# A head's output product in front of the next head's context, and the last layer's key and value products in pieces, in a four-layer attention kernel

## The edit

In the head loop the output product of head h - 1 is issued before the context of head h. Four of the twelve key products move from between the attentions into heads 14 and 15 and the end of the first one, with VectorE's two small operations for the mask row moved to head 12; the four value products are issued as one, one and two. VectorE's addition for the values goes behind the norm of the MLP; the MLP's hidden products take their banks in another order, and only the last pair waits for that addition. `NG` is 4 and `EC` is 2.

```diff
--- before.py
+++ after.py
@@ -155,7 +155,7 @@
     p += norm("b", (6, 2)) + fill('b', 3) + tokens("ao", (4, 5), "s") + norm("c", (6, 2)) + tokens("co", (4, 5), "s") + norm("d", (6, 1))
     p += mlp("m1", (2, 3, 0, 7), (4, 5), "s")
     p += norm("g", (6, 1)) + norm("h", (4, 5)) + norm("i", (2, 3))
-    p += [(f"m2h{m}", "s", pin) for m, pin in enumerate((4, 5, 2, 3))] + [(f"m2o{e}", "s", e) for e in range(EC)]
+    p += [(f"m2h{m}", "s", pin) for m, pin in enumerate((5, 2, 3, 4))] + [(f"m2o{e}", "s", e) for e in range(EC)]
     p += [("q3", "v", 7), ("k3a", "s", 4), ("k3b", "s", 5), ("v3", "v", 6), ("own", "v", 7)]
     p += [("lo", "v", 0), ("jT", "s", 5), ("m3h0", "s", 1), ("m3h1", "s", 2), ("m3o", "v", 3)]
     return p
@@ -438,8 +438,8 @@
             g.wait_ge(S("ln_rows"), TC * (LN[tag] + 1))
             g.tensor_tensor(x[:, :, :], x[:, :, :], rows2(name), ALU.add).then_inc(S("x_biased"), 1)
 
-        def pe_inner(pe, tag, wa):
-            for m in range(FC // 2):
+        def pe_inner(pe, tag, wa, pairs=range(FC // 2)):
+            for m in pairs:
                 pe_channels(pe, turns.open(pe, f"{tag}h{m}"), lambda k, e: wa[:, k, (2 * m + e) * P:(2 * m + e + 1) * P],
                             lambda k: xT[:, k, :])
 
@@ -1428,6 +1428,18 @@
                 else:
                     m.then_inc(S("l2_head"), 1)
 
+            def tail_part(n):
+
+                if a == 0:
+                    if n == 0:
+                        context_keys_ready(pe)
+                    pe_context_keys(pe, ((0, 0),) if n == 0 else ((0, 1),) if n == 1 else ((0, 2), (1, 0)))
+                    return
+                if n == 0:
+                    pe.wait_ge(S("l3_in"), 16)
+                    pe.wait_ge(S("l2_q"), H2)
+                pe_context_values(pe, ((0, 0),) if n == 0 else ((0, 1),) if n == 1 else ((1, 0), (1, 1)))
+
             pe.wait_ge(S(f"wq{a + 1}_in"), 16)
             queries(0)
             keep_awake(pe, 3, 2)
@@ -1445,14 +1457,14 @@
                     scores(h + 2)
                 if h % 2 == 1 and 3 <= h and h // 2 + 2 < H2 // 2:
                     queries(h // 2 + 2)
-                if a == 1 and h >= H2 - TC:
-
-                    pe.wait_ge(S("l3_in"), 16)
-                    pe.wait_ge(S("l2_q"), H2)
-                    pe_context_values(pe, [h - H2 + TC])
-                context(h)
+                if h == H2 - 2:
+                    tail_part(0)
+                if h == H2 - 1:
+                    tail_part(1)
                 if h:
                     output(h - 1)
+                context(h)
+            tail_part(2)
             output(H2 - 1)
 
         def act_heads(s, a):
@@ -1553,6 +1565,8 @@
                 if h % 2 == 1 and 3 <= h and h // 2 + 2 < H2 // 2:
                     queries(h // 2 + 2)
                 head_out(h)
+                if a == 0 and h == H2 - 4:
+                    dve_key_row(v)
 
         def summed_heads(v, a):
 
@@ -1602,7 +1616,7 @@
         def pe_layer2(pe):
             for a in range(2):
                 if a:
-                    pe_context_keys(pe)
+                    pe_context_keys(pe, [(g, k) for g in range(NG) for k in range(EC + 1)][4:])
                 else:
                     keep_awake(pe, 0, 3)
                 pe_norm(pe, "gh"[a])
@@ -1613,10 +1627,11 @@
             keep_awake(pe, 0, 7)
             pe_norm(pe, "i")
             keep_awake(pe, 0, 2)
-            pe.wait_ge(S("r_v"), 1)
             wait_norm_out(pe, "i")
             pe.wait_ge(S("fc_in"), 32)
-            pe_inner(pe, "m2", fc1)
+            pe_inner(pe, "m2", fc1, range(FC // 2 - 1))
+            pe.wait_ge(S("r_v"), 1)
+            pe_inner(pe, "m2", fc1, range(FC // 2 - 1, FC // 2))
             banks = [turns.open(pe, f"m2o{e}") for e in range(EC)]
             pe.wait_ge(S("x_biased"), 6)
             for e in range(EC):
@@ -1652,11 +1667,9 @@
                     dve_norm(v, "g", rows=summed_rows(v, "m1o"), x_written=rows_written(v, "m1o"))
                 dve_norm_out(v, "gh"[a], *L2_NORMS[a])
                 dve_heads(v, a)
-                if a == 0:
-                    dve_key_row(v)
-            dve_values3(v, 0, ps[:, VALUE_BANK, :])
             dve_norm(v, "i", rows=summed_heads(v, 1), x_written=heads_written(v, 1))
             dve_norm_out(v, "i", 'c_ln_mlp_scale', 'c_ln_mlp_offset')
+            dve_values3(v, 0, ps[:, VALUE_BANK, :])
 
         def pool_layer2(g):
             for a in range(2):
@@ -1671,24 +1684,27 @@
 
         VALUE_BANK = 4
 
-        def pe_context_keys(pe):
+        def context_keys_ready(pe):
             pe.wait_ge(S("kw_in"), 16)
             pe.wait_ge(S("key_row"), 2)
-            pe.wait_ge(S("l2_exp"), H2)
-            for g in range(NG):
+            pe.wait_ge(S("l2_exp"), H2 - 1)
+
+        def pe_context_keys(pe, steps):
+
+            for g, k in steps:
                 o = ps[:, g // 2, (g % 2) * T:(g % 2 + 1) * T]
-                for k in range(EC):
+                if k < EC:
                     pe.matmul(o, kw_pad[:, k, g * P:(g + 1) * P], ctxT[:, k, :], start=(k == 0), stop=False)
+                    continue
                 m = pe.matmul(o, sel_part, key_part, start=False, stop=True)
                 if g % 2 == 1:
                     m.then_inc(S("r_k_full"), 1)
 
-        def pe_context_values(pe, chunks):
-            for c in chunks:
-                for k in range(EC):
-                    m = pe.matmul(ps[:, VALUE_BANK, c * E:(c + 1) * E], ctxT[:, k, c * P:(c + 1) * P], vw3[:, k, :], start=(k == 0),
-                                  stop=(k == EC - 1))
-            if chunks[-1] == TC - 1:
+        def pe_context_values(pe, steps):
+            for c, k in steps:
+                m = pe.matmul(ps[:, VALUE_BANK, c * E:(c + 1) * E], ctxT[:, k, c * P:(c + 1) * P], vw3[:, k, :], start=(k == 0),
+                              stop=(k == EC - 1))
+            if steps[-1] == (TC - 1, EC - 1):
                 m.then_inc(S("r_v_full"), 1)
 
         def act_context_keys(s):
```

## What the kernel has to compute

```python
# layer 2; B, Q, D, H, K, F = 4, 32, 256, 16, 128, 1024: called twice, then the MLP
def _cross_attention(q_in, kv_in, wq, bq, wk, bk, wv, bv, wo, bo, bias_k, bias_v):
    qh = (q_in @ wq + bq).reshape(b, q_len, H, K)
    kh = (kv_in @ wk + bk).reshape(b, t, H, K)
    vh = (kv_in @ wv + bv).reshape(b, t, H, K)
    kh = jnp.concatenate([kh, jnp.broadcast_to(bias_k, (b, 1, H, K))], axis=1)
    vh = jnp.concatenate([vh, jnp.broadcast_to(bias_v, (b, 1, H, K))], axis=1)
    logits = jnp.einsum('bqhk,bthk->bhqt', qh, kh) / scale
    weights = jax.nn.softmax(logits, axis=-1)
    ctx = jnp.einsum('bhqt,bthk->bqhk', weights, vh).reshape(b, q_len, H * K)
    return ctx @ wo + bo
...
# layer 3; x is the context ctx_2048 here, latents the output of layer 2
h = jnp.concatenate([x, latents], axis=1)
kv = (h @ kv_w + kv_b).reshape(b, p + k_len, NH, DH, 2)
kmat, v = (kv[..., 0], kv[..., 1])
```

## The kernel as it stood

| | |
|---|---|
| time, median of 3 runs | 422.77 us (422.36 to 422.95) |
| profiled execution: its own time / span of its slowest core | 422.58 / 420.6 us |
| spans of the 8 cores | 419.1 to 420.6 us |
| granted TensorE clock | 0.992 to 0.996 of full speed |
| TensorE matmul busy | 381.7 us, 91% |
| VectorE / ScalarE / GpSimd busy | 47% / 48% / 36% |
| first attention's heads (first transposes to last output product) | about 222.5 to 279.6 us |
| second attention's heads | about 296.9 to 353.9 us |

### Profiler output for the unedited kernel

The page is one execution under the profiler, slowest core; times in us unless marked ns, Lnnn a source line. Parts: engine busy times, 40 slices in busy tenths (PEclk is TensorE's granted clock), DMA queues, the critical chain, the costliest instruction groups (busy, mean ns, idle before and its releaser), DMA issues.

```text
span 420.6 us, 6851 instructions; the slowest of 8 cores (419.1 to 420.6 us)
## 1 busy us (share of the span) xinstructions
PE 381.7 (91%) x2484; PEld 317.6 (76%) x2484; DVE 196.7 (47%) x513; ACT 202.2 (48%) x494; POOL 149.9 (36%) x186
## 2 busy tenths in 40 slices
PE   2897999998899888998999999989999998997797
PEld 2575888977678676687878989767798987885476
DVE  3339944438731497312144665533455554026510
ACT  2230425428773287814155556524565651418743
POOL 3430113635224452212145757443476744000000
PEclk9999899999899999999999999999999999999999
DMA  7995513271011020039098000018000000000000
GB/s 176 310 334 184 153 51 124 67 211 51 29 49 51 19 83 2 1 123 327 2 307 293 0 2 1 2 57 268 0 3 0 2 0 2 0 2 0 2 2 12
DMA packets 9524, 34.72 MB, mean 83 GB/s; under 512 B 1074, under 2 KB 2452, under 8 KB 7444
## 3 DMA queue, kind: packets, MB, share of 16 engines
q1 hardware_dynamic: 9492, 34.29, 25.7%
HBM read 34.16 MB, written 0.13 MB: 82 GB/s over the span
## 4 chain that ended last, share of the span: by engine, by line
PE 73%; issue 10%; DVE 7%; POOL 5%; ACT 3%; DMA 1%; SPq 0%; DVEq 0%; POOLq 0%; ACTq 0%
PE ps L389 10%; PE ps L1415 7%; PE ps L1395 6%; PE ps L1424 6%; PE ps L1377 4%; PE ps L624 4%; PE ps L366 3%; PE ps L1406 3%; PE ps L609 2%; PE ps L710 2%; POOL w_lo L591 2%; PE ps L1383 2%; PE ps L458 2%; PE ps L1630 2%; ACT kv_zone L1861 2%
## 5 line engine op out<-in xcount | busy, mean ns | idle before, releaser
L1591 POOL TENSOR_TENSOR z_a<-z_a,z_w 128x512 f32<-128x512 f32 x32 | 33.1, 1039 | 50.2 <-DVE z_w L1527 49.1
L591 POOL TENSOR_TENSOR w_lo<-z_s,w_hi 128x512 fp32r<-128x512 f32 x24 | 30.7, 1282 | 49.6 <-DVE z_a L871 26.4
L1465 ACT ACTIVATE z_a<-ps,z_w 128x257 f32<-128x257 f32 x64 | 29.8, 472 | 20.4 <-DVE z_w L1519 20.4
L1415 PE MATMUL ps<-z_a,kv_zone 128*128 128x256 f32 x128 | 34.6, 392 | 1.8 <-DVE w_lo L1539 1.6
L1474 ACT ACTIVATE z_a<-ps 128x512 f32<-128x512 f32 x32 | 19.1, 597 | 34.5 <-PE ps L1406 34.5
L1395 PE MATMUL ps<-kv_zone,z_w 128*128 128x257 f32 x128 | 33.2, 382 | 0.2
L1537 DVE TENSOR_SCALAR w_hi<-ps,cols 128x256 fp32r<-128x256 f32 x32 | 15.5, 484 | 35.1 <-PE ps L1424 34.5
L1415 PEld LDWEIGHTS ps<-z_a,kv_zone 128*128 128x128 f32 x128 | 21.8, 189 | 10.4 <-ACT z_a L1474 8.7
L1119 ACT ACTIVATE z_a<-z_a 128x256 f32<-128x256 f32 x64 | 28.3, 503 | 0.0
L1519 DVE TENSOR_REDUCE z_w<-ps 128x2 f32<-128x514 f32 x32 | 22.2, 694 | 12.0 <-PE ps L1395 12.0
L1424 PE MATMUL ps<-w_hi 128*128 128x256 f32 x64 | 23.9, 373 | 2.3 <-DVE w_lo L1539 2.3
(11 more groups left out here) (252 smaller groups left out, 935.4 us busy)
## 6 DMA issues: line engine op xcount, KB each, us to landing
z_s<-wkv_dram SPq DMA_DIRECT2D x32, 256.0 KB, 3.4
z_a<-w_dram SPq DMA_DIRECT2D x2, 1024.0 KB, 12.1
z_w<-w_dram SPq DMA_DIRECT2D x2, 1024.0 KB, 7.3
z_s<-wq_dram SPq DMA_DIRECT2D x1, 2048.0 KB, 9.4
z_a<-wo_dram SPq DMA_DIRECT2D x1, 2048.0 KB, 11.4
z_a<-wq_dram SPq DMA_DIRECT2D x1, 2048.0 KB, 9.8
z_w<-wo_dram SPq DMA_DIRECT2D x1, 2048.0 KB, 16.6
z_a<-fc_dram SPq DMA_DIRECT2D x2, 1024.0 KB, 19.9
```

Source lines behind the costliest of these rows:

```text
L591: g.tensor_tensor(w_lo[:, c], src, w_hi[:, c].bitcast(F32), ALU.subtract).then_inc(S("kv_lo"), 1)
L1415: m = pe.matmul(ps[:, 6, 0:T], vh[a][:, kc, h * D2:(h + 1) * D2], prT[h % 2][:, kc, :], start=(kc == 0), stop=(kc == 1))
L1465: m = s.activation(pr[h % 2][:, q, :], ps[:, 2 * (h % 2) + q, 0:KEYS], ACT.Exp, bias=small["neg"][h % 2][:, q:q + 1], accum_out=small["sum ...
L1591: g.tensor_tensor(part, part, wide(small["inv"][h % 2], 2, [P, TC, T]), ALU.mult).then_inc(S("l2_norm"), 1)
```

## Forecast, written ahead of the run

The prediction took TensorE to set the pace in the 32-head layer. Gains of 3.0 - 0.2 (heads) + 1.4 (heads 14, 15) + 1.8 (key products) = 6.0 us gave 416.9 us, range 415.6 to 419.3.

## Measured

New time over old: 0.9891, so faster.

The changed kernel took 417.82 us (median, 417.19 to 419.57), against 422.77 us; the ratio is 0.9891 (95% interval 0.9853 to 0.9929), or 4.6 us less (3.0 to 6.2). The profiled execution took 417.79 us, with a span of 415.8 us on its slowest core against 420.6. It is 1.1% faster (the interval leaves no room for an equal time), inside the forecast range, and by 5 us where 5.9 had been forecast.

What follows compares the result with a forecast made beforehand.

Steps and rivals of the forecast that it cites:

- The key products: Between the attentions: twelve key products take 5.29 us; four leaving gives 1.8 us, the norm being ready in about 3.4.
- Moving VectorE's value additions: Behind the norm: the value rows ended before the last output product did, so moving them gains nothing.
- The reason for the gain in the heads: Heads without a query product: context waits 0.19 us for ScalarE's copy; the output product in between removes this wait.
- The size in the ordinary heads: Eight heads in each attention (1, 2, 4, 6, 8, 10, 12, 13): 16 x 0.19 = 3.0 us, less 0.2.
- the 0.2 us taken off for this: Output product now needs VectorE's 1.17 us pair first; 1.31 us of transposes and scores just cover it; 0.2 us deducted.
- The size in heads 14 and 15: Heads without scores: from 3.08 to 1.17 + 0.71 + 0.86, or 2.74 us; 4 x 0.34 = 1.4 us gained.
- The sum: Whole kernel: 3.0 - 0.2 + 1.4 + 1.8 = 6.0 us gained, all on the path.
- The way to slower: One more 0.5 us VectorE operation before the pair: 20 heads wait 0.36 us longer, 424.4 us; chance of slower 0.03.

## Afterwards

### Why the prediction was right, and which steps of it failed

**The main cause.** The change is 5 us faster for two separate reasons. Issuing the output product ahead of the context gives about 3.05 us: with that alone the heads of each attention took 1.5 us less, and the kernel 420.4 us against 422.8. In nine heads of each attention it shortens, by 0.14 us, the handovers of a loop between TensorE and the pair of VectorE operations that splits the context; in head 1 it fills a wait of TensorE for ScalarE's copy, 0.28 us. Moving four of the twelve key products from between the attentions into the heads gives 1.80 us: with the pieces alone that stretch fell from 6.27 to 4.47 us while the heads kept their length, and the kernel took 420.5 us. The two parts add up to the 4.8 us by which the spans differ.

**The key products: right.** The forecast was that they are the only work on the path there, that the norm is ready in time, and that four of twelve are worth 1.8 us; 1.80 was measured. In the changed kernel the norm's last VectorE operation ends at 281.25 and the remaining key products at 281.64, so moving more of them could gain 0.4 us at most. The pieces vanish in TensorE's waits at the end of an attention. Moving VectorE's value additions gave nothing, as forecast: the MLP norm's transposes come 3.17 us after the last output product's end in both kernels.

**The reason for the gain in the heads: wrong, but for one head.** The prediction said that the context waits for ScalarE's copy of the probabilities, 0.19 us in a head without a query product, and that the output product in between gives the copy the time it needs. In head 1 of each attention that is so: there the copy ends 0.28 us after the pair. For the other heads the trace did name the copy as releaser too. But the context waits for two things that ended 0.04 us apart, and the other one bound: VectorE's pair of operations that splits the context of the head before. With the copy 0.06 us longer these heads stayed at 3.07 us, and only heads 0 and 1 grew, by 0.07 us together. With half of the pair left out they fell from 3.07 to 2.97 us in the old order, where the copy then bound, and from 2.94 to 2.88 us in the new order, where TensorE was then without a wait. So it was partly luck that the number came out near: the wait of 0.19 us was there, but more time for the copy is not what took 0.14 us of it away.

So in the heads from 2 on without a query product there is a loop in both orders: the pair, then one product that needs it, then the other, then the pair again, since the pair has one buffer and one bank. In the old order it goes pair, context, output product (3.07 us), in the new one pair, output product, context (2.94 us). The change did not take the loop away; it shortened its handovers. Measured in heads 14 and 15, where nothing else is in the way: from the end of the pair to the product that needs it 0.14 us before (272.38 to 272.52) and 0.05 after (274.18 to 274.23); from that product's start to the pair's first operation 1.92 us before (272.52 to 274.44) and 1.89 after (274.23 to 276.12). These are 0.12 us of the 0.14; the rest is within rounding. The second stretch hides a larger change: VectorE follows TensorE's end by 0.10 us before (274.34 to 274.44) and by 0.03 after (273.15 to 273.18), while the two products take 1.82 us before and 1.86 after. With the two waits of the context merely swapped in the old order, the pair's first and the copy's second, heads fell to 3.04 us, so 0.04 us comes from a second wait that TensorE handled after the first. In head 1, where the copy comes last, the same swap lengthened the gap behind it from 0.04 to 0.14 us. The Trainium skill (Perfetto Trace Analysis, "Identifying Dependency Chains") says that an instruction which waits on several engines may have semaphore instructions with the further conditions in front of it; the 0.04 us of the swapped waits agrees with that. Why the swap gave only 0.04 of the 0.09 us at this handover is not explained. VectorE's pair waits for both products too, and in the old order the one that ends last stands second there as well; no run swapped those two waits.

**The size in the ordinary heads: a little high.** For eight heads of each attention 0.19 us each was forecast, less 0.2 us in all, 2.8 us; 2.5 us was measured, 0.28 us in head 1 and 0.14 in each of the other seven. The prediction had seen that the output product would now wait for the pair, and held that 1.31 us of transposes and scores just cover it. The failed term is the 0.2 us taken off for this: the output product takes 0.76 instead of 0.71 us in each of the 16 heads, 0.8 us in all. The pair ends before the scores do (258.09 against 258.36 us), but TensorE wants it earlier: with half of the pair left out it loads the output product's first weights 0.38 us before the scores end (258.70 against 259.08), and in the changed kernel only 0.21 us before (258.15).

**The size in heads 14 and 15: mis-sized.** The prediction put such a head at the pair's 1.17 us plus 0.71 and 0.86, or 2.74 us, and the gain at 4 x 0.34 = 1.4 us. Measured: 0.98 + 0.88 + 1.07 = 2.93 us, a gain of 4 x 0.14 = 0.6 us. The pair with its handovers was shorter than put in, 1.07 instead of 1.17 us. The failed term is the output product. 0.71 us is its length in an unbroken stream; after a wait it takes 0.98, as the row of the last output product before the change already showed. It was shortened to 0.71 although the same sum let it start out of a wait.

**The sum.** Forecast 2.8 + 1.4 + 1.8 = 6.0 us; measured 2.5 + 0.6 + 1.8 = 4.9. The miss of 1.1 us lies in the heads alone, 0.8 of it in heads 14 and 15. The way to slower, one more VectorE operation in front of the pair, did not come about: in heads 14 and 15 the pair's first operation starts 0.03 us after the context's end.

### What to carry to other kernels

Where an instruction waits for two engines whose work ends within a tenth of a microsecond, the releaser that the profile names may be the wrong one: compare the gap from each end to the start, and look for stretches where TensorE's own work changes but the period does not. Here a period that stayed at 3.07 us with 0.87, 0.43 or nothing between the products was a loop through another engine. Look at the first rounds of a loop by themselves: in head 1 TensorE waited for another engine than in the heads behind it. When work is taken out of such a loop's shadow, cost each product at the length that it has after a wait, not at its length in a stream; and where a product has two waits, try the one that ends last first: it gave 0.04 us a head here.

### What the runs showed of the hardware that was not expected

ScalarE's copy of 128x512 from the accumulator memory took 0.60 us in one piece and 0.66 us in two halves of 128x256, although two activations of 128x256 that add a bias took 0.84 us in a row (those behind the key products in the kernel before). TensorE's weight load started 0.12 us after the end of VectorE's pair behind two waits with the pair's second, and 0.08 us with the pair's first. After ScalarE's copy, when that came last, it started within 0.05 us with the copy's wait first, and after 0.11 us with the copy's wait second (226.87 to 226.98).
